# A cross-attention layer whose context is turned by DMA instead of TensorE, with the mapped keys of the third tile behind the attend product

## The diff under test

The context of elements 1 to 31 is no longer turned by TensorE. SyncE issues a DMA transpose of its rows, seen as 16-bit words, from DRAM (`turn_ctx`); even partitions then hold the lower halves of the float32 words and odd ones the upper halves. Four DMAs part these into planes of 128 partitions (`part_planes`); ScalarE copies the upper halves and GpSimd the lower ones into float32 words (`ctx_bits`), from which ScalarE rounds `ctxT_hi` and VectorE subtracts `ctxT_lo`, one instruction each for the whole element. The value tiles move to the two T banks, the transposes of `x` to the ring of four. The key map keeps 3 tiles in place of 5. In a body TensorE's order is now: keys, kv of b - 1, mapped keys of tiles 0 and 1, attend product of b - 1, mapped keys of tile 2, values.

```diff
+    ctx_rows = ctx_dram.rearrange("b s h -> (b s) h").bitcast(U16)
@@ rings of banks
+            for r in range(GB):
+                T_RING += [("wo", r, 0)] + [("v", r, j) for j in range(NT)]
-                M_RING += [("kt", r, c) for c in range(KC)] + [("kmap", r, i) for i in range(2 * HPC)]
-                M_RING += [("wo", r, 0)] + [("v", r, j) for j in range(NT)]
+                for c in range(KC):
+                    M_RING += ([("x", 0, c)] if r == 0 else []) + [("kt", r, c)]
+                M_RING += [("kmap", r, i) for i in range(2 * HPC)]
@@ key map
-                return 2 * NT - 2 if j == NT - 1 else b % 2 * 2 + j
+                return NT - 1 + j
@@ sync
+                    def turn_ctx(b):
+                        if b >= 2:
+                            sp.wait_ge(planes_ld, (b - 1) * 64)
+                        row = min(b * SK, B * SK - SKX)
+                        sp.dma_start(turned_ctx, ctx_rows[row:row + SKX, :], transpose=True).then_inc(ctx_turned, 16)
+                    def part_planes(b):
+                        sp.wait_ge(ctx_turned, b * 16)
+                        if b == 1:
+                            sp.wait_ge(ctx_t, NT)
+                        else:
+                            sp.wait_ge(upper_ok, b - 1)
+                            sp.wait_ge(lower_ok, b - 1)
+                        skip = b * SK - min(b * SK, B * SK - SKX)
+                        for w in range(2):
+                            for i in range(2):
+                                sp.dma_start(planes[i * P // 2:(i + 1) * P // 2, w, :, 0:SK],
+                                             turned_ctx[w:P:2, i:2 * KC:2, skip:skip + SK]).then_inc(planes_ld, 16)
@@ sync, body of b
+                            if b + 1 < B:
+                                part_planes(b + 1)
...
-                            if r < 2:
-                                load_ctx(g, r + 2)
-                            elif mode != "last":
-                                load_ctx(g + 1, r - 2)
...
                             if b >= 2:
                                 store_attn(b - 2)
+                            if b + 2 < B:
+                                turn_ctx(b + 2)
@@ gpsimd, between the masked bias and the columns of ones of b
+                        if 0 < b < B - 1:
+                            lower_halves(b + 1)
+                    def lower_halves(n):
+                        pool.wait_ge(planes_ld, n * 64)
+                        if n >= 2:
+                            pool.wait_ge(ctx_lo, NT + n - 1)
+                        pool.tensor_copy(halves[:, :, 0:SK, 0], planes[:, 0, :, 0:SK]).then_inc(lower_ok, 1)
@@ scalar
+                    def upper_halves(n):
+                        act.wait_ge(planes_ld, n * 64)
+                        if n >= 2:
+                            act.wait_ge(ctx_lo, NT + n - 1)
+                        nc.scalar.activation(halves[:, :, 0:SK, 1], planes[:, 1, :, 0:SK], ACT.Copy).then_inc(upper_ok, 1)
+                    def hi_ctx(n):
+                        act.wait_ge(upper_ok, n)
+                        act.wait_ge(lower_ok, n)
+                        if n >= 2:
+                            act.wait_ge(v_mm, (n - 1) * NT)
+                        nc.scalar.activation(ctxT[n % 2][0][:, :, 0:SK], ctx_bits[:, :, 0:SK], ACT.Copy).then_inc(ctx_hi, 1)
@@ scalar, body of b behind the copies of the keys
                                 if turns:
-                                    hi_ctx(g, mode, r + 1, 0)
+                                    upper_halves(b + 1)
+                                kv_copy(b - 1)
                                 for j in range(NT - 1):
                                     kmap_lower_out(b, j)
-                                if turns:
-                                    hi_ctx(g, mode, r + 1, 1)
-                                kv_copy(b - 1)
+                                denominators(b - 1)
                                 kmap_lower_out(b, NT - 1)
-                                denominators(b - 1)
...
+                                if turns:
+                                    hi_ctx(b + 1)
@@ vector, body of b: the subtraction behind the first value tile
+                                if not opening and j == 0 and turns:
+                                    lo_ctx(b + 1)
@@ tensor, body of b behind the keys
-                            elif turns:
-                                transpose_ctx(g, mode, r + 1, 0)
-                                transpose_ctx(g, mode, r + 1, 1)
...
-                            if not opening:
+                                kv(b - 1)
                                 pe.wait_ge(kt_ok, (b + 1) * KC)
                                 mapped_keys(g, r, (0, 1))
-                                kv(b - 1)
+                                if r == 1:
+                                    pe.wait_ge(qmap_ok, (g + 1) * NP)
+                                attend(b - 1, (r - 1) % GB)
...
                                 mapped_keys(g, r, (2,))
...
                             for j in range(NT):
                                 values(g, r, j)
-                                elif j == 0 and turns:
-                                    transpose_ctx(g, mode, r + 1, 2)
```

More of the change, by code:

```diff
@@ L21 @@
 BF16 = mybir.dt.bfloat16
+U16 = mybir.dt.uint16
 ALU = mybir.AluOpType
@@ L50, in flamingo_gated_layer @@
     SKE = SK + SK % 2
+    SKX = -(-SK // 16) * 16
     F4 = HPC * FD
@@ L164, in flamingo_gated_layer @@
             room("qmap_rest", NP * GQ - HID)
+            first_rows = ctx_nat[:, 1]
+            flat_nat = ctx_nat[:].rearrange("p a j d -> p (a j d)").bitcast(U16)
+            turned_ctx = flat_nat[:, 0:2 * KC * SKX].rearrange("p (k t) -> p k t", t=SKX)
+            planes = flat_nat[:, NT * H * 2:NT * H * 2 + 2 * KC * SKX].rearrange("p (w k t) -> p w k t", w=2, t=SKX)
+            ctx_bits = kmap[:].rearrange("p t f -> p (t f)")[:, 0:KC * SKX].rearrange("p (k t) -> p k t", t=SKX)
+            halves = ctx_bits.bitcast(U16).rearrange("p k (t w) -> p k t w", w=2)
             mask_nat = recip[0:B, 0:SK]
@@ L201, in flamingo_gated_layer @@
             first_ld = [sem(f"first_ld{j}") for j in range(NT)]
-            ctx_ld = [sem(f"ctx_ld{i}") for i in range(2)]
+            ctx_turned, planes_ld, upper_ok, lower_ok = (sem(n) for n in ("ctx_turned", "planes_ld", "upper_ok", "lower_ok"))
             w_ld = [sem(f"w_ld{i}") for i in range(2)]
@@ L246, in turned @@
                 return (t // 2 + 1) * 16 * parts
[L251 to L257, removed]
+            T_RING = []
+            for r in range(GB):
+                T_RING += [("wo", r, 0)] + [("v", r, j) for j in range(NT)]
             def modes(g):
@@ L280, in flamingo_gated_layer, with t_bank, start_bank, x_bank @@
             }
[L282 to L285, removed]
+            def t_bank(job):
+                return bank[T_BANKS[T_RING.index(job) % 2]]
             def m_bank(job):
                 return bank[M_BANKS[M_RING.index(job) % 4]]
+            def start_bank(j):
+                return bank[T_BANKS[j] if j < 2 else M_BANKS[-1]]
+            def x_bank(g, c):
+                return bank[T_BANKS[(c + 1) // 2 % 2]] if g == 0 else m_bank(("x", 0, c))
             def wait_emptied(pe, ring, nb, g, job):
                 n = ring.index(job) - nb
-                if ring[n][0] == "wo" and n >= 0 and g == NG - 1 and ring[n][1] == GB - 2:
-                    pe.wait_ge(ln, 1)
+                while n >= 0 and g == 0 and ring[n][0] == "x":
+                    n -= nb
+                if n >= 0 and ring[n][0] == "wo" and g == NG - 1 and ring[n][1] >= GB - 2:
+                    pe.wait_ge(ln, (ring[n][1] - (GB - 2)) * LN_STEPS + 1)
                     return
@@ L641, in group @@
                             masked_bias_and_ones(b)
+                            if b == 0:
+                                lower_halves(1)
                             if b == B - 3:
@@ L939, in setup_mask, with lo_first, lo_ctx @@
                         nc.vector.tensor_copy(maskT[0:TT[-1][1], NT - 1, :], src[0:TT[-1][1], NT - 1, :]).then_inc(setup_lo, 1)
-                    def lo_ctx(g, mode, r, j):
-                        b = g * GB + r
+                    def lo_first(j):
                         t0, n = TT[j]
-                        dve.wait_ge(ctx_hi, b * NT + j + 1)
-                        hi, lo = (t[:, :, t0:t0 + n] for t in ctxT[r % 2])
-                        nc.vector.tensor_tensor(lo, t_bank(mode, ("ctx", r, j))[:].rearrange("p (c t) -> p c t", c=KC)[:, :, 0:n],
+                        dve.wait_ge(ctx_hi, j + 1)
+                        hi, lo = (t[:, :, t0:t0 + n] for t in ctxT[0])
+                        nc.vector.tensor_tensor(lo, start_bank(j)[:].rearrange("p (c t) -> p c t", c=KC)[:, :, 0:n],
                                                 hi.bitcast(F32), ALU.subtract).then_inc(ctx_lo, 1)
+                    def lo_ctx(n):
```

(74 more changed lines are left out.)

83 lines of the change are left out of this document (30 added, 53 removed).

## The computation

```python
q, k, v = heads(layernorm(x), Wq, bq), heads(ctx, Wk, bk), heads(ctx, Wv, bv)
q_prime = relu(q @ Wqf.T)                       # 64 features a head
k_prime = relu(k @ Wkf.T) * mask
kv  = einsum('bhnf,bhne->bhfe', k_prime, v)
out = einsum('bhmf,bhfe->bhme', q_prime, kv) / (einsum('bhmf,bhf->bhm', q_prime, k_prime.sum(2)) + 1e-8)
x = x + tanh(g_xattn) * (out @ Wo.T + bo)
h = rmsnorm(layernorm(x)) * w_norm
value, gate = split(act_quant(h) @ ternary(w_gv).T)
x = x + tanh(g_ffn) * (h_residual + act_quant(value * silu(gate)) @ ternary(w_out).T)
```

## Where the time went without the edit

| | |
|---|---|
| median of 3 runs | 1281.16 us (1280.88 to 1284.63) |
| profiled execution | 1278.35 us, span 1276.6 us |
| granted TensorE clock, mean | 0.993 |
| TensorE matmul busy | 1245.1 us (98%) |
| VectorE busy | 756.1 us (59%) |
| ScalarE busy | 551.0 us (43%) |
| GpSimd busy | 251.5 us (20%) |
| DMA queue 1 | 121.87 MB, 35.0% of 16 engines |

### Its profile

One profiled execution on the slowest core, in us unless ns is written; L12 is line 12 of the kernel. 1 busy time (PEld: TensorE's weight loads), 2 busy tenths in 40 slices (PEclk: granted clock), 3 DMA queues, 4 the chain that ended last, 5 costly groups with the idle time before them and its releaser, 6 DMA issues.

```text
span 1276.6 us, 29198 instructions
## 1 busy us (share of the span) xinstructions
PE 1245.1 (98%) x12580; PEld 982.1 (77%) x12580; DVE 756.1 (59%) x1327; ACT 551.0 (43%) x958; POOL 251.5 (20%) x208
## 2 busy tenths in 40 slices
PE   7999999999999999999999999999989999999977
PEld 6898989989898998989899898989745555555533
DVE  5255526535652663565266356526588888888863
ACT  4445444533434343343434344343435554545532
POOL 1011102001110200111020011103124444434421
PEclk9999999999999999999999999999999999999999
DMA  5234414332222323222232322353534344444413
GB/s 181 87 120 143 130 53 133 94 89 65 72 81 73 111 71 90 65 72 83 70 99 83 90 65 72 92 154 82 147 108 126 97 120 102 112 116 106 105 33 83
DMA packets 181034, 123.80 MB, mean 97 GB/s; under 512 B 121826, under 2 KB 146954, under 8 KB 180778
## 3 DMA queue, kind: packets, MB, share of 16 engines
q1 hardware_dynamic: 180682, 121.87, 35.0%
q10 hardware_dynamic: 224, 0.07, 0.0%
HBM read 79.83 MB, written 19.40 MB: 78 GB/s over the span
## 4 chain that ended last, share of the span: by engine, by line
PE 92%; DVE 3%; DMA 1%; issue 1%; POOL 1%; ACT 0%; SPq 0%; ACTq 0%; DVEq 0%; POOLq 0%
PE m_banks L1262 16%; PE m_banks L1264 15%; PE m_banks L1263 15%; PE m_banks L1522 8%; PE bank L1366 7%; PE m_banks L1408 7%; PE bank L1559 6%; PE bank L1522 4%; PE bank L1341 3%; PE m_banks L1495 2%; PE bank L1381 2%; PE bank L1262 2%; PE bank L1264 2%; PE bank L1263 2%; PE bank L1349 1%
## 5 line engine op out<-in xcount | busy, mean ns | idle before, releaser
L795 ACT ACTIVATE kT_qT<-m_banks,bias_col 128x361 f32<-128x361 f32 x128 | 71.8, 563 | 239.5 <-PE m_banks L1264 239.5
L1262 PE MATMUL m_banks<-ctxT_hi,wkT_hi 128*128 128x362 f32 x512 | 172.7, 337 | 0.2 <-issue 0.2
L1154 DVE SCALAR_TENSOR_TENSOR vones<-m_banks,maskT,bv_masked 128x512 f32<-128x512 f32 (+1 forms) x96 | 72.0, 750 | 164.6 <-PE m_banks L1264 162.8
L1263 PE MATMUL m_banks<-ctxT_lo,wkT_hi 128*128 128x362 f32 x512 | 168.7, 329 | 0.0
L1264 PE MATMUL m_banks<-ctxT_hi,wkT_lo 128*128 128x362 f32 x512 | 168.3, 329 | 0.0
L945 DVE TENSOR_TENSOR ctxT_lo<-bank,ctxT_hi 128x512 fp32r<-128x512 f32 (+1 forms) x95 | 62.7, 660 | 171.8 <-ACT ctxT_hi L690 171.6
L1262 PE MATMUL m_banks<-wvT_hi,ctxT_hi 128*128 128x512 f32 (+1 forms) x384 | 157.7, 411 | 0.0
L595 POOL TENSOR_TENSOR bv_masked<-bv_bc,maskT 128x1536 f32<-128x1536 f32 x32 | 89.8, 2807 | 329.3 <-DVE vones L1154 324.0
L1264 PE MATMUL m_banks<-wvT_hi,ctxT_lo 128*128 128x512 f32 (+1 forms) x384 | 151.2, 394 | 0.0
L1263 PE MATMUL m_banks<-wvT_lo,ctxT_hi 128*128 128x512 f32 (+1 forms) x384 | 150.8, 393 | 0.0
L1522 PE MATMUL m_banks<-wgvT,hT 128*128 128x512 bf16 x560 | 130.0, 382 | 7.1 <-DVE u L1066 7.1
(11 more groups left out here) (148 smaller groups left out, 2200.9 us busy)
## 6 DMA issues: line engine op xcount, KB each, us to landing
w_stage<-in_L_ffn_w_gv SPq DMA_DIRECT2D x32, 512.0 KB, 4.2
ctx_nat<-in_ctx SPq DMA_DIRECT2D x31, 512.0 KB, 5.1
w_stage<-in_L_ffn_w_out SPq DMA_DIRECT2D x16, 512.0 KB, 4.2
ctx_nat<-in_ctx SPq DMA_DIRECT2D x32, 210.0 KB, 5.4
attn_scratch<-attn_sb SPq DMA_DIRECT2D x32, 200.0 KB, 4.1
attn_in<-attn_scratch SPq DMA_DIRECT2D x25, 256.0 KB, 3.2
x_in<-in_x SPq DMA_DIRECT2D x25, 256.0 KB, 3.5
out_dram<-o_sb SPq DMA_DIRECT2D x25, 256.0 KB, 2.3
```

Source lines behind the costliest of these rows:

```text
L795: nc.scalar.activation(kT[:, c, :], m_bank(("kt", r, c))[:, 0:SK], ACT.Identity, bias=bias_col[:, 1, c:c + 1]).then_inc(kt_ok, 1)
L1154: nc.vector.scalar_tensor_tensor(value_columns(j, n), m_bank(("v", r, j))[0:n, :].rearrange("p (h e) -> p h e", e=HD), maskT[0:n, j, b:b + ...
L1262: nc.tensor.matmul(out_, lh, rh, start=(k == 0), stop=False)
L1263: nc.tensor.matmul(out_, lh, rl, start=False, stop=False)
```

## Forecast, written ahead of the run

TensorE was taken to set the pace, at 92% of the chain of waits. The sum was 1281 less 37 for transposes plus 23 for bank waits, giving 1267 us, between 1248 and 1292.

## Timing with the edit

Slower: a run takes 2.3% more time than it did.

The changed kernel takes 1312.16 us, median of 5 runs (1303.92 to 1316.67), against 1281.16 us before: a ratio of 1.0231 (95% interval 1.0196 to 1.0265). The forecast was 1267 us. The profiled execution (1303.92 us, span 1302.2 us, mean granted clock 0.983) is the fastest of the five; the other four ran at a mean clock of 0.970 to 0.975.

What follows compares the result with a forecast made beforehand.

Steps and rivals of the forecast that it cites:

- About 37 us leave the path: On TensorE: of about 38 us of context transposes, those of elements 1 to 31 go, taking about 37 us off the path.
- TensorE waits some 0.75 us a body, 23 us: At mapped keys of tile 2: TensorE waits for banks that ScalarE and VectorE empty, 23 us in 31 bodies.
- What comes in is mostly off it: Added turn (6 us), four plane copies (about 5 us) and half copies lie mostly off TensorE's path, in 26 us bodies.
- strongest way to slower: In SyncE's queue: turn, plane copies, weight stores wait for one another; kv copy late; 2 us a body, 1304 us; slower 0.22.

## Afterwards

### Why the prediction was wrong

It forecast 1267 us as 1281, less 37 for the transposes taken off TensorE, plus 23 for a wait for banks; the kernel took 1312.

The main cause of the measured outcome: the context's planes land late in the first eight bodies, so that ScalarE's kv copy (of the kv product, which the attend product needs), which stands behind its copy of the upper halves out of those planes, is late, TensorE stops for up to 7.6 us, and its granted clock then falls to the lower level. With ScalarE's copy no longer waiting for the planes, and nearly the same traffic, the kernel took 1294.9 us, 17 us less; with three quarters of the plane copies left out it took 1291.6 us. Without the late planes the change is still 10 to 14 us slower than the kernel before (1281.16 us; ratios 1.0105 and 1.0087), so the lateness is the larger part of the loss and not the whole. Of the forecast's miss of 45 us it is 17 to 20; the other 25 to 28 us come from waits and clock that the sum left out, and from transposes worth some 4 us less; they are told below.

The terms, one by one:

- "About 37 us leave the path." This held, nearly. In an undisturbed group of four in the middle, 111.0 us against 111.5, TensorE newly stops about 3.8 us (17.1 us of waits for banks, kv rows and weight statistics in the 500 us from 280 to 780, which hold 4.5 groups), so the transposes are worth about 4.3 us a group, 1.1 us a body, 33 us in 31 bodies.
- "TensorE waits some 0.75 us a body, 23 us." This held too: 18.4 us in 25 recorded waits, 0.74 us each; 22 us in 28 and 29 waits in the two runs whose traces show nearly all of them.
- "What comes in is mostly off it." This step failed. One size was wrong: the four plane copies, put at 5 us without a row, took 8.9 us from the first issue to the last landing, so that turn and planes were 16 us and not 11 (the turn took 7.3 us for an estimated 6, each half copy 1.8 for 1.5 to 2.5). And the sizes were set against the length of a body, and not against when SyncE comes to issue the transfers. In the first two groups each body's third weight load waits for a sum that ScalarE makes late in the body; eight such waits cost SyncE 131 us, and the turn of the element after next stands behind them. The kernel before had these waits as well (171 us), so its trace showed them. With the turn moved ahead of that load alone, the waits for the kv copy fell from 11.9 to 2.4 us. The kernel still took 1304.3 us, in part because the earlier planes also brought GpSimd's half copy forward onto VectorE's work on `x`: three stops of 1.3 to 2.6 us in the first two groups, and 13.7 us at the lower clock behind the last.
- The kv product's own wait was not in the sum: it moved ahead of the mapped keys, onto VectorE's rows of the attention, 7.3 us in all. Nor were TensorE's stops under issue (idle with nothing that the profile shows to wait for), 7.5 us at the mapped keys and 1.3 us at the attend product.
- Nor was the clock. It is two levels, 1.2 and 2.4 GHz; it fell during the 7.6 us stop, and when TensorE went on at 77.7 us it worked 5 us at the lower level. Four of the six stops of 1.4 to 2.2 us in the first 280 us had a fall in them or soon behind them as well, and two had none. In the profiled execution TensorE worked 37.8 us at the lower level, 16.4 us before; at half speed that is 18.9 - 8.2 = 11 us lost. The median run had a mean clock of 0.975 against 0.983, and so lost more.

The balance of the profiled executions closes: waits of TensorE 76.4 - 28.3 = +48 us, clock +11 us, transposes -33 us by the estimate above, together +26; the spans differ by 25.6 us.

The prediction named this path as its strongest way to slower, with planes behind the end of the kv product and ScalarE's kv copy late, at 1304 us. It gave it a steady 2 us in each body. In truth most bodies were undisturbed and a few lost up to 7.6 us, plus the clock; that 1304 lies near the measured 1312 is luck. The Trainium skill's page "DMA: Bandwidth & Descriptors", section "Anatomy of one DMA — SWDGE (gpsimd) path", says that a DMA engine never waits on a semaphore: the wait is spent on the issuing sequencer before dispatch. This case's trace agrees, since the turn was issued at 59.18 us, directly behind 14.59 us of weight loads that do not concern it.

An order that would avoid the wait for banks, mapped keys of the third tile behind the first value tile, took 1358.0 us: ScalarE's ternary weights, SyncE's stores of them and the planes all slipped, and the wait for the kv copy grew to 35.7 us. So the slack of the planes is small in most bodies, and the place of the third tile is part of what keeps it.

Left open: what remains of 10 to 14 us without late planes is, by the trace of the run in which ScalarE does not wait for them, 36 us of waits that the kernel before did not have (22 for banks, 7.3 for kv rows, 6.8 under issue) and 6 us of clock, against the 33 to 37 us gained: 5 to 9 us, where that execution was 8.5 us longer. No run took these apart. With only the order on ScalarE changed, the kv copy ahead of the upper halves, the wait for the kv copy went too and the kernel still took 1313.0 us; its stops under issue grew to 15.2 us, and why is open. That these stops are the loading of instructions is likely by the traces, but no run changed it: in the nine traces, of 51 stops under issue of over 0.4 us from 60 us on, 50 ended 1.2 to 1.6 us behind the end of a 16 KB packet of one instruction queue, whose packets come about 11 us apart (median, changed kernel).

### What to carry to other kernels

Before work moves from a busy engine to DMA, write down the order of the queue that will issue it, with every wait that stands ahead of it in every phase of the kernel, set-up phases too; the transfer's duration alone does not say when it lands. A wait of that queue that cost nothing before can cost much when less lies ready behind it: here the waits were 171 us before and 131 us after. A copy that an in-order engine makes for later use should have its input sure to be there: here ScalarE not waiting for it at all gave back 17 us, while moving that copy behind the one that TensorE waits for gave nothing. Ask also what an earlier input sets off: with the planes earlier, or not waited for, GpSimd's copy ran into VectorE's work and took back much of the gain. Four copies that are issued together land later than the median of one (8.9 against 6.1 us). Count a stop of TensorE as more than its length, for the clock can fall behind it.

### What the runs showed of the hardware

- The clock: in the changed kernel stops of 7.6, 1.5, 2.2, 1.4 and 1.6 us between 60 and 280 us each had a fall in them or soon behind them, but another one of 1.4 us had none, so the length alone does not decide. The mean granted clock of the first 280 us was 0.94, while 17 stops of 0.74 us in the middle left it at 1.00.
- GpSimd held up VectorE in some instructions. Of four calls that normalize rows of `x` (100x512 float32) the one beside a GpSimd instruction of 2.99 us took 2.98 us, and the one beside a second, of 2.04 us, took 2.06 us; alone such a call took 0.54 us. Not every VectorE instruction was held: four calls of statistics (100x512) ran through in 2.46 us beside a GpSimd instruction of 2.76 us. The Trainium skill's page "SBUF — State Buffer", section "SBUF: two separate sides", calls the port that the two engines share an exclusive lock held for a whole instruction, not a split of bandwidth, for VectorE instructions of certain kinds. The traces agree: the four calls' sum grew from 4.35 to 5.87 us when the second GpSimd instruction came forward, in both runs in which it did.
- A 16-bit DMA transpose of 368x1024 from DRAM kept SyncE's queue 4.6 us (median, 3.2 to 11.0) in issuing alone.
- TensorE's stops under issue ended at nearly one distance behind instruction packets: the 1.54 us stop that ended at 104.5 us in the changed kernel did so 1.26 us behind the end of a 16 KB packet, and 50 of 51 such stops in all the traces 1.2 to 1.6 us behind one.
